# Scores from four row blocks stacked on the partitions, a prologue by halves, and another order of the tail

## The edit

The score part is written anew for all tiles. Four products of 128 columns, one for each block of rows, accumulate into one bank; each has W1 in its own 32 columns of a 128-column stationary operand that is zero elsewhere (`cw1_wide`), so block j lands on partitions 32j to 32j + 31. Tanh then covers 128 partitions by 128 columns, the rows of scores come from two products of 128 columns, and their columns from one. This needs the bias and v on all four groups of partitions, made by one small product in the prologue. In tile 0, x is loaded, transposed and copied in halves, the quantised activations too, and the last transposed block of x1 is copied apart from the first three. The masks are built without a fill ahead of them, the weight sums, row counts and weight splits stand in other slots, the table for gelu is loaded after the exponentials, the quantised weights of layer 0 are transposed in fp32 and rounded back on the way out of PSUM, and some products of `ones` are dropped. At the end, the gate and up products of the last feed-forward stand ahead of some down products, its low halves are all on VectorE, and copy, transposes, sum and store of the last tile go in two halves.

```diff
 
 LAG = 5
 LAST_LAG = 3
+
+END_LAG = 2
+IDLE_END = 2
 RING = 6
 
 
 
 EXPERTS_BEFORE = 4
-HIGH_PRE = {3: (0, 1, 2), 4: (3, 4, 5), 17: (6,), 22: (7, 8), 23: (9,), 24: (10,), 25: (11,)}
-LOW_PE = {9: (0, 1, 2, 3), 20: (4, 5, 6, 7, 8), 24: (9, 10, 11)}
-LOW_TAKE = {9: (0, 1, 2), 14: (3,), 22: (4,), 23: (5, 6), 24: (7, 8), 25: (9,), 26: (10,), 28: (11,)}
+HIGH_PRE = {3: (0,), 4: (1, 2, 3), 8: (4, 5), 9: (6,), 17: (7, 8), 22: (9, 10), 24: (11,)}
+LOW_PE = {3: (0,), 9: (1, 2, 3, 4), 20: (5, 6, 7, 8), 24: (9, 10, 11)}
+LOW_TAKE = {8: (0,), 9: (1,), 10: (2, 3), 17: (4,), 22: (5, 6), 24: (7, 8), 25: (9, 10), 26: (11,)}
 
 
 IDLE_FIRST = 5
-IDLE_AFTER = {0: 2, 2: 3, 7: 1, 8: 3, 17: 2, 18: 1}
-IDLE_IN_BANK_OF = {26: (2, 9), 27: (2, 9), 28: (2, 9), 29: (1, 9), 38: (2, 10)}
+IDLE_AFTER = {0: 1, 2: 2, 7: 1, 8: 3}
+IDLE_IN_BANK_OF = {26: (2, 9), 27: (2, 9), 28: (2, 9), 29: (1, 9), 38: (1, 10)}
 
 SPLIT_FIRST = {3: (4, 0), 4: (4, 1), 7: (4, 2), 9: (5, 0), 12: (5, 1), 13: (5, 2), 15: (6, 0), 16: (6, 1), 17: (6, 2),
                18: (7, 0), 19: (7, 1), 20: (7, 2), 23: (8, 0), 26: (8, 1), 28: (8, 2)}
...
     for g in range(BASE[NT]):
         t = TILE_OF[g]
         p = g - BASE[t]
-        due = p - (LAST_LAG if t == NT - 1 else LAG)
+        due = p - (LAG if t < NT - 1 else LAST_LAG if p < NE else END_LAG)
         if t < NT - 1 and p >= EXP_SLOT + 2:
...
 
     def by_dve(g):
         t = TILE_OF[g]
-        return g - BASE[t] in (low_dve_first if t == 0 else LOW_DVE)
+        pos = g - BASE[t]
+        if t == NT or t == NT - 1 and pos >= NE:
+            return True
+        return pos in (low_dve_first if t == 0 else LOW_DVE)
...
+
+        cw1_wide = sb("cw1_wide", [P, NBLK * (P + A)])
+        bv = sb("bv", [A, 2])
+        bv_all = sb("bv_all", [P, 2])
+        repeat = sb("repeat", [A, P])
+        own_block = sb("own_block", [P, NBLK])
+        v_all = sb("v_all", [P, NB, LB])
 
...
-            pool.affine_select(out=mask[:, 0], in_=mask[:, 0], compare_op=ALU.is_ge, fill=NEG, base=0,
+            pool.wait_ge(const_ok, 13)
+            zeros = zero[:, :].unsqueeze(1).to_broadcast([P, LB, S])
+
+            pool.affine_select(out=mask[:, 0], in_=zeros, compare_op=ALU.is_ge, fill=NEG, base=0,
                                pattern=[[-P, LB], [1, S]], channel_multiplier=-1).then_inc(const_ok, 1)
...
                 if slot == 1:
-                    act.wait_ge(xaT_ok, t + 1)
-                    act.activation(xT[:, :], bank_a[:, :], ACT.Copy).then_inc(xT_ok, 1)
+                    if t == 0:
+                        for h in range(2):
+                            act.wait_ge(xaT_ok, h + 1)
+                            act.activation(xT[:, half_cols(h)], xaT_bank[h][:, half_cols(h)], ACT.Copy)\
+                                .then_inc(xT_ok, 1)
+                    else:
+                        act.wait_ge(xaT_ok, t + 2)
+                        act.activation(xT[:, :], bank_a[:, :], ACT.Copy).then_inc(xT_ok, 1)
                 if slot == 3:
                     act.wait_ge(attn_ok, t + 1)
-                    act.activation(tanhT[:, :], bank_b[0:A, :], ACT.Tanh, bias=cb1[:, 0:1]).then_inc(tanh_ok, 1)
+                    act.activation(tanhT, bank_b[:, 0:P], ACT.Tanh, bias=bv_all[:, 0:1]).then_inc(tanh_ok, 1)
                 if slot == 4 and t == 0:
                     act.wait_ge(prefix_ok, 1)
...
                             act.activation(q2T[:, j, :], turn_bank(t, j)[:, 0:TT // 2].bitcast(BF16), ACT.Copy)\
                                 .then_inc(q2T_ok, 1)
+                if slot == 37 and t == 0:
+                    act.wait_ge(x1T_first_ps, 1)
+                    act.activation(xT_hi[:, first_cols], x1T_bank(0)[:, first_cols], ACT.Copy).then_inc(xhi_first_ok, 1)
                 if slot == END:
                     act.wait_ge(x1T_ps, t + 1)
                     at_least(act, up_ok, BASE[t])
-                    act.activation(xT_hi[:, :], x1T_bank(t), ACT.Copy).then_inc(xhi_ok, 1)
...
+            def last_take():
+                act.wait_ge(down_ok, CHUNKS)
+                act.wait_ge(ylo_ok, NT)
+                for i in range(2):
+                    cols = slice(i * S, (i + 1) * S)
+                    act.activation(acc[:, cols], down_ps[:, BANK[NT - 1, "ffn"], cols], ACT.Copy, scale=STEP * STEP)\
+                        .then_inc(fT_ok, 1)
...
-                    act.wait_ge(first_in, 16 * 3)
+                    act.wait_ge(wide_ok, 5)
                 layer0(slot, 0)
+                if slot == 8:
+                    act.activation(warm[:, :], half[:, 0:1], ACT.Gelu)
                 for n in LOW_TAKE.get(slot, ()):
...
                 tile(t, t + 1 if t + 1 < NT else None)
             mixture_high(NT - 1)
+            high(BASE[NT] - 1)
+            gate_silu(BASE[NT])
+            gate_silu(BASE[NT] + 1)
+            high(BASE[NT])
+            gate_silu(BASE[NT] + 2)
+            high(BASE[NT] + 1)
             ffn_take(NT - 2)
-            for g in range(BASE[NT], CHUNKS):
-                gate_silu(g)
-                high(g)
-            ffn_take(NT - 1)
+            high(BASE[NT] + 2)
+            last_take()
 
 
         @block.vector
         def _(dve):
             def kinds():
 
-                dve.wait_ge(first_in, 16 * 3)
...
+            def wide_weights():
+                dve.memset(cw1_wide[:, :], 0.0).then_inc(wide_ok, 1)
+                dve.wait_ge(const_ok, 8)
+                dve.tensor_reduce(own_block[:, :], ident[:, :].rearrange("p (j a) -> p j a", j=NBLK), AX_X, ALU.add)\
+                    .then_inc(wide_ok, 1)
+                dve.tensor_copy(repeat[:, :].rearrange("p (j a) -> p j a", j=NBLK),
+                                ident[0:A, 0:A].unsqueeze(1).to_broadcast([A, NBLK, A])).then_inc(wide_ok, 1)
+                dve.wait_ge(cw_in, 16)
+                dve.wait_ge(wide_ok, 3)
+                dve.tensor_copy(cw1_wide[:, :].rearrange("p (j c) -> p j c", j=NBLK)[:, :, 0:A],
+                                cw1[:, :].unsqueeze(1).to_broadcast([P, NBLK, A])).then_inc(wide_ok, 1)
+
+            def repeated_small():
+                dve.wait_ge(bv_ps, 1)
+                dve.tensor_copy(bv_all[:, :], down_ps[:, 0, 0:2]).then_inc(wide_ok, 1)
+                dve.wait_ge(wide_ok, 5)
+                dve.tensor_scalar(v_all[:, :, :].rearrange("p b l -> p (b l)"), own_block[:, :], bv_all[:, 1:2], None,
+                                  ALU.mult).then_inc(wide_ok, 1)
 
             def first_kind_id():
...
             def transposed_quantised():
+
                 dve.wait_ge(wqT_ok, 2)
                 for n, dst in enumerate((w1q[:, :], w2q[:, :, :].rearrange("p c d -> p (c d)"))):
-                    ins = dve.tensor_copy(dst, down_ps[:, 0, :].bitcast(BF16)[:, n * H:(n + 1) * H])
+                    ins = dve.tensor_scalar(dst, down_ps[:, n, :], ROUND, None, ALU.subtract)
                 ins.then_inc(wqT_read, 2)
-
 
...
                                                  op1=ALU.add).then_inc(x1_ok, 1)
+                if slot == 38 and t == 0:
+                    dve.wait_ge(xhi_first_ok, 1)
+                    dve.tensor_tensor(xT_lo[:, first_cols], x1T_bank(0)[:, first_cols],
+                                      xT_hi[:, first_cols].bitcast(F32), ALU.subtract)
                 if slot == END:
                     dve.wait_ge(xhi_ok, t + 1)
-                    dve.tensor_tensor(xT_lo[:, :], x1T_bank(t), xT_hi[:, :].bitcast(F32), ALU.subtract)\
-                        .then_inc(xlo_ok, 1)
+                    cols = last_cols if t == 0 else slice(0, TT)
+                    dve.tensor_tensor(xT_lo[:, cols], x1T_bank(t, NBLK - 1)[:, cols], xT_hi[:, cols].bitcast(F32),
+                                      ALU.subtract).then_inc(xlo_ok, 1)
 
             def low(g):
...
                         layer0(pos, ahead)
+                    if g == BASE[NT] - 1:
...
                 if slot == 0:
                     for row in (pmax, smax, neg_row):
                         dve.memset(row[:, :], NEG).then_inc(fills_ok, 1)
+                    wide_weights()
                     kinds()
-                    sum_weights()
+                    repeated_small()
                     first_kind_id()
+                    sum_weights(0)
                 if slot == 18:
                     dve.wait_ge(small_in, 16 * 6)
                 layer0(slot, 0)
                 if slot == 6:
+                    sum_weights(1)
+                    counts()
                     quantise_weights()
-                    counts()
                 if slot == 13:
                     transposed_quantised()
-                if slot == 38:
+                if slot == END:
                     mixture_scalars()
             for t in range(NT):
                 tile(t, t + 1 if t + 1 < NT else None)
-            mix(NT - 1, NX - 1)
-            mixture_low(NT - 1)
-            for g in range(BASE[NT], CHUNKS):
-                multiply(g)
-                if by_dve(g):
```

(141 more changed lines are left out.)

83 lines of the change are left out of this document (46 added, 37 removed).

## What the kernel has to compute

```python
def layer0_pool(hidden, W1, b1, v, kind):            # b=8, s=256, d=128, a=32
    attn_in = jnp.tanh(jnp.einsum('bsd,da->bsa', hidden, W1) + b1)
    scores = jnp.einsum('bsa,a->bs', attn_in, v)
    mask = jnp.where(kind == 0, prefix_m[None], jnp.where(kind == 1, postfix_m[None], cloze_m[None]))
    p = softmax(jnp.where(mask, scores[:, None, :], NEG_INF), axis=-1)
    return jnp.einsum('bjl,bld->bjd', p, hidden) / jnp.sum(mask, axis=-1)[..., None]

def layer0_ffn(x):                                    # 128 -> 512 -> 128
    h = bitlinear(layernorm(x, ln1_g, ln1_b), w1, b1)
    h = layernorm(gelu(h), ln2_g, ln2_b)
    return bitlinear(h, w2, b2)
    # bitlinear rounds its input by row to -128..127 and its weights to -1, 0, 1

def layer1_experts(h, gates, sg):                     # 8 experts and a shared one, 128 -> 512 -> 128
    expert_outs = jnp.einsum('ebsf,efd->ebsd', silu(h @ Wg) * (h @ Wu), Wd)
    shared = (silu(h @ Sg) * (h @ Su)) @ Sd
    return (1 - sg) * jnp.einsum('be,ebsd->bsd', gates, expert_outs) + sg * shared

def layer1_ffn(x):                                    # 128 -> 384 -> 128, weights int32 / 127
    return (silu(x @ w_gate.T) * (x @ w_up.T)) @ w_down.T

x = x + layer0_ffn(layer0_pool(x, ...))               # x: (8, 256, 128) float32
x = x + layer1_ffn(layer1_experts(x, ...))
```

## Where the time went without the edit

| what | before |
|---|---|
| median of three runs | 435.45 us (433.14 to 436.88) |
| the profiled execution: its time, its span | 436.42 us, 434.6 us |
| mean granted TensorE clock | 0.979 of full speed |
| TensorE (PE) busy | 409.3 us, 94% |
| VectorE (DVE), ScalarE (ACT), GpSimd (POOL) busy | 67%, 65%, 46% |
| the chain of waits: PE, DVE, ACT, issue | 49%, 18%, 16%, 12% |
| first product of the first expert chunk, in the chain of waits | 47.31 us |
| granted clock in 10 to 15, 15 to 20 and 55 to 63 us | 0.52, 0.80, 0.79 |
| first gate product of the last feed-forward | 421.28 us |
| last transposes start | 430.13 us |

### Profiler output for the unedited kernel

One profiled execution on the slowest core, in us unless ns is written; L12 is line 12 of the kernel. 1 busy time (PEld: TensorE's weight loads), 2 busy tenths in 40 slices (PEclk: granted clock), 3 DMA queues, 4 the chain that ended last, 5 costly groups with the idle time before them and its releaser, 6 DMA issues.

```text
span 434.6 us, 5983 instructions
## 1 busy us (share of the span) xinstructions
PE 409.3 (94%) x1859; PEld 303.8 (70%) x1859; DVE 292.5 (67%) x614; ACT 283.7 (65%) x492; POOL 197.8 (46%) x208
## 2 busy tenths in 40 slices
PE   8979899899899999999999999999999999999983
PEld 6745577667566767677677777667677888888852
DVE  5888464978895564958985574867975654544543
ACT  5389657487688547477696557577796555555552
POOL 6220362535545452543546553543556245355431
PEclk9799989999999989999999999999999999999997
DMA  7435010030000000000000000000000000000001
GB/s 242 130 107 180 26 48 24 26 97 26 1 0 2 25 2 0 1 2 0 25 2 1 26 0 2 0 0 4 24 1 2 0 2 1 2 0 0 2 0 50
DMA packets 14768, 11.72 MB, mean 27 GB/s; under 512 B 1424, under 2 KB 11920, under 8 KB 14736
## 3 DMA queue, kind: packets, MB, share of 16 engines
q1 hardware_dynamic: 14496, 11.32, 8.7%
q10 hardware_dynamic: 240, 0.02, 0.0%
HBM read 10.28 MB, written 1.05 MB: 26 GB/s over the span
## 4 chain that ended last, share of the span: by engine, by line
PE 49%; DVE 18%; ACT 16%; issue 12%; POOL 2%; SPq 1%; DMA 1%; ACTq 0%; DVEq 0%; POOLq 0%
DVE silu L1020 8%; ACT silu L691 6%; PE gate_ps L1249 5%; PE down_ps L1249 5%; PE down_ps L1250 5%; PE up_ps L1249 5%; PE up_ps L1250 4%; PE gate_ps L1250 4%; PE down_ps L1252 4%; PE up_ps L1252 4%; PE gate_ps L1252 4%; ACT h_hi L684 3%; DVE lnx L922 2%; DMA silu<-in_L_ffn_w_down 1%; DVE acc L1036 1%
## 5 line engine op out<-in xcount | busy, mean ns | idle before, releaser
L575 POOL TENSOR_TENSOR h_lo<-silu,h_hi 128x512 fp32r<-128x512 f32 x115 | 153.6, 1335 | 164.5 <-ACT h_hi L684 164.3
L1020 DVE TENSOR_TENSOR silu<-silu,up_ps 128x512 f32<-128x512 f32 x156 | 106.9, 685 | 103.3 <-ACT silu L691 51.5
L684 ACT ACTIVATE h_hi<-silu 128x512 fp32r<-128x512 f32 x156 | 98.4, 630 | 107.8 <-DVE silu L1020 107.8
L691 ACT ACTIVATE silu<-gate_ps 128x512 f32<-128x512 f32 x156 | 91.5, 587 | 13.3 <-PE gate_ps L1252 8.0
L1249 PE MATMUL gate_ps<-xT_hi,wx_hi 128*128 128x512 f32 x140 | 61.5, 439 | 2.8 <-ACT silu L691 2.4
L1249 PE MATMUL up_ps<-xT_hi,wx_hi 128*128 128x512 f32 x144 | 59.5, 414 | 4.4 <-DVE silu L1020 4.2
L1252 PE MATMUL up_ps<-xT_hi,wx_lo 128*128 128x512 f32 x144 | 57.5, 399 | 0.0
L1249 PE MATMUL down_ps<-h_hi,wx_hi 128*128 128x512 f32 x144 | 57.5, 399 | 0.0
L1250 PE MATMUL up_ps<-xT_lo,wx_hi 128*128 128x512 f32 x144 | 57.1, 397 | 0.0
L1252 PE MATMUL down_ps<-h_hi,wx_lo 128*128 128x512 f32 x144 | 57.1, 396 | 0.0
L1250 PE MATMUL down_ps<-h_lo,wx_hi 128*128 128x512 f32 x144 | 57.0, 396 | 0.0
(11 more groups left out here) (226 smaller groups left out, 570.8 us busy)
## 6 DMA issues: line engine op xcount, KB each, us to landing
stage<-in_L_cond_Wg SPq DMA_DIRECT2D x8, 256.0 KB, 2.8
stage<-in_L_cond_Wu SPq DMA_DIRECT2D x8, 256.0 KB, 2.8
stage<-in_L_cond_Wd SPq DMA_DIRECT2D x8, 256.0 KB, 2.9
xin<-in_x SPq DMA_DIRECT2D x4, 256.0 KB, 2.5
out<-x_all SPq DMA_DIRECT2D x4, 256.0 KB, 2.2
x_all<-in_L_ffn_w SPq DMA_DIRECT2D x2, 256.0 KB, 3.6
b_bc<-in_L_ffn_b SPq DMA_DIRECT2D x1, 256.0 KB, 5.0
g_bc<-in_L_ffn_ln_g SPq DMA_DIRECT2D x1, 256.0 KB, 4.6
```

What stands on the lines that cost most here:

```text
L575: pool.tensor_tensor(h_lo[:, g % RING, :], prod[:, g % 3, :], h_hi[:, g % RING, :].bitcast(F32), ALU.subtract).then_inc(lo_pool_ok, 1)
L684: act.activation(h_hi[:, g % RING, :], prod[:, g % 3, :], ACT.Copy).then_inc(hi_ok, 1)
L691: act.activation(silu[:, g % 3, :], gate_ps[:, g % 2, :], ACT.Silu, scale=step).then_inc(silu_ok, 1)
L1020: dve.tensor_tensor(prod[:, g % 3, :], silu[:, g % 3, :], up_ps[:, g % 2, :], ALU.mult)\
```

## A guess before measuring

TensorE bounds from the first expert chunk on, a chain over all engines before, a serial chain at the very end. Scores 4.5, prologue 4 and tail 4 sum to 12.5 us, less 1.5: 435.45 less 11 is 424.5 us, range 419.5 to 430.5.

## Timing with the edit

Change in run time: -3.2%.

The changed kernel takes 421.74 us (median of four runs, 421.65 to 423.30) against 435.54 for the kernel before in the same comparison; the ratio is 0.9683, with a 95% interval of 0.9657 to 0.9709. It is 3.2% faster. The profiled execution took 421.80 us with a span of 420.0, which is 14.6 us less than the span before. The mean granted clock rose from 0.979 to 0.998.

A forecast was written before the change was run, and what follows sets the result against it.

The forecast's parts named there:

- The scores of three tiles: Tiles 1 to 3: rows save about 0.5 us, columns 0.3, tanh wait 0.25; some 1.5 each, 4.5 in all.
- the first product: Score part of tiles 1 to 3: it keeps its 512 columns in all, so no saving was counted for it.
- The half clock: First ten chunks: TensorE could get half speed, about 18 us more, ending at 442; slower by over 1% had chance 0.03.
- The prologue: Ahead of the first expert chunk: earlier rows of tile 0, emptied ScalarE and smaller last copies, together put at 4 us.
- the rows of scores: Prologue, tile 0: rows, at 8.21 us before, would come about 1.1 us earlier.
- ScalarE is emptied from 20 to 46 us: Prologue: four takes and the gelu table load move before or into ScalarE's idle 4.42 us; no separate size.
- The copies into xT_hi and xT_lo: End of prologue: the last copies shrink to a quarter of their columns; xT_lo alone took 0.70 us.
- The tail: Last feed-forward and end: 2 us from order, 1.5 from low halves, 0.5 from ends; 4 us in all.
- The 1.5 us that the forecast took off its sum of 12.5 for later waits: Whole kernel: 1.5 us of the summed 12.5 us gain would be swallowed by later waits, leaving 11.

## Review

### Why the prediction was right, and where its steps were not

The kernel was forecast at 424.5 us and took 421.74, against 435.54 before. The main cause of the gain is the new score part in the main stage: put alone into the kernel before, it took that stage, from the transposes of x of tile 1 to those of x1 of tile 3, from 287.0 to 279.5 us. The new tail alone took the last stretch from 99.2 to 95.7 us, and the new prologue, which also keeps TensorE's clock up, ended 3.0 us earlier in the changed kernel. That is 7.7 + 3.8 + 3.0 = 14.6 us in the profiled executions of the two kernels (rounded). The prologue's part is the least certain: the old one ended between 47.58 and 49.79 us in four traces, the new one at 45.29 us in the changed kernel and between 46.62 and 48.59 in three others, and the medians are 13.8 us apart and not 14.6.

- **The scores of three tiles, forecast to give 4.5 us by shorter products and a shorter tanh: this direct part was right.** Where the clock fell in neither kernel, behind the scores of tile 3, the changed kernel gained 1.64 us: 0.42 from the rows (0.95 to 0.53 from their start to that of the columns), 0.73 from the columns and 0.49 from all ahead of them. In that last part the tanh is shorter by 0.31 us and the first product, which was forecast to stay as it was, by 0.16. Three tiles make 4.9 us.
- **The step that was missed is the clock behind the scores, 3.0 us.** In the profile before, TensorE ran at its lower level (0.50 granted) for about three microseconds behind the scores of tiles 1 and 2, which cost 1.5 us each; in the changed kernel it never did there. The half clock was seen ahead of the run only as a danger of the change (half speed through the first ten chunks, 18 us, of which nothing came: the granted clock was 1.00 from 10 to 65 us). It was there as a cost of the kernel before, in the granted clock of 0.79 from 55 to 63 us, and the question that was not asked is what TensorE did just ahead of it: two microseconds of products over 32 of its 128 partitions. The five traces with such products have one or two falls behind tiles 1 and 2, and none behind tile 3; the six traces whose products cover 128 partitions have none. Filling the wait for tanh (435.51 us) and widening the one-column products (435.72) left the falls in place. The nearest test made two microseconds of short products over 128 and over 32 partitions, all else equal: the main stage took 282.61 and 284.42 us, with the clock down behind one tile in the second alone (the whole kernels 425.67 and 429.22 us, where differences between prologues come in). This is one trace of each, and which tile is hit stays open.
- The Trainium skill ("TensorE: Matmul & The Clock Gate", section "Why this matters for your kernels") says that a single product over 32 partitions takes the same time as one over 128. The traces agree: the rows made twice took 1.03 us either way, and the difference showed only in the clock behind them.
- **The prologue, forecast at 4 us, gave 3.04 between the two traces; the rows of scores came 0.54 us earlier and not 1.1.** The reason given, that ScalarE is emptied from 20 to 46 us, was mostly wrong in place. With the old order of weight halves and the late gelu table put back, the kernel took 425.05 us, so the order is worth about 3 us; but 2.5 of the 3.05 us in its trace were lost before the first product of the hidden layer at 23 us. ScalarE copied the columns of scores behind three high halves, TensorE stood 1.96 us for them, and the granted clock then fell to 0.50 from about 13 to 19 us. With eight filler products in that place the clock stayed up there, and the kernel took 424.23 us. Later in the prologue the changed kernel's chain of waits lies on VectorE from 23.6 to 39.3 us, and only the other 0.5 us were lost there.
- The copies into xT_hi and xT_lo were forecast to shrink to a last quarter ahead of the first gate product. From the last transposed block of x1 to that product it took 0.74 us instead of 1.07, so this is worth 0.33. The product came 3.25 us ahead, and 0.2 of that was given back at once: TensorE stood 0.36 us for the x of tile 1, which had not landed.
- **The tail, forecast at 4 us, gave 3.84.** Of it 1.5 us lie ahead of the first gate product of the last feed-forward (2 were forecast), 1.4 between that and the last down product (7.40 to 6.04; 1.5 were forecast), and 0.95 behind that (5.87 to 4.92; 0.5 were forecast). These are stretches and not edits: the reasons given for them (order, low halves on VectorE, ends by halves) were not tested one by one. Part of the 0.95 is again the clock, which no term counted: in the kernel before, the last four transposes ran at 0.50 granted and took 1.11 us, where four such transposes took 0.60 at 1.00 earlier in the same trace; the changed kernel's ran at 1.00.
- **The 1.5 us that the forecast took off its sum of 12.5 for later waits were not lost.** TensorE bounds the main stage, and from the scores of one tile to those of the next the lead changed by +0.1 and -0.3 us. So the allowance and the missing 3.0 us both made the forecast too slow, and only the 1.0 us too much in the prologue went the other way. The total fell within the range by the range's width of 5 us on that side, not because the sum was right; that is in part luck.

### What to carry to other kernels

When the granted clock falls in a stretch where TensorE is busy, look at the microseconds ahead of it for products that use few partitions, and try to stack them on more before adding fillers; here the shorter work gave 4.9 us of the main stage's 7.7, and the clock most of the rest. A change of order on another engine should be priced at the first product that waits for it, since standing there can also cost the clock behind it. And a part taken alone into the old kernel can look poor: the scores gained 7.6 us in the main stage and 3.0 in the total, as 2.2 us were lost in the prologue and 2.0 by a fall of the clock near the end. Compare stages, not only totals.

### What the runs showed of the hardware that was not expected

The clock makes a kernel's time jump by steps. Thirteen executions of the kernel before in one comparison had mean clocks of 0.990, 0.981 to 0.983, or 0.979, with times of 433.32, about 435.5 to 436.0, and 436.4 to 436.84 us. One fall in the main stage is worth 1.6 us there (285.43 and 287.03 us with one and two). Which falls make up each step is not shown, as only traces show them, and the fall in the prologue itself lasted between 4 and 7 us in four traces of the same prologue.

The prologue has a step of its own, which the granted clock does not show. The first products ran at half pace while it read 1.00. In the changed kernel the pace doubled ahead of the first score product, in another execution of the same prologue (that of the changed kernel with one-column products for the scores of the later tiles) only after it. The first score product in each, in that order:

```profile
6.00 1.06 PE L1256 MATMUL bank_b<-hid,cw_wide 128*128 128x128 f32 x8
```

```profile
6.07 1.91 PE L1256 MATMUL bank_b<-hid,cw_wide 128*128 128x128 f32 x8
```

That made the rows of scores 1.10 us late (8.77 for 7.67) and the transposes of x of tile 1 by 1.33. It explains most of what that kernel took beyond its direct cost, and it would fit the one slower run of the changed kernel (423.30), which has no trace. Of four traces of this prologue only that of the changed kernel has the early doubling; in the other three the first score product took 1.91 us, and two of them (427.86 and 430.22 us) also had the clock at 0.50 from about 26 to 30 us, with the prologue ending at 48.03 and 48.59 us instead of 45.29. The Trainium skill ("TensorE: Matmul & The Clock Gate", section "Part 1: The HAM clock gate") says that how many products run slow at a start varies from run to run of the same kernel. The four traces agree with it. Which of the dropped fillers would make the early doubling certain was not tried.
